# Up-projection of the experts as pairs of 64-row matmuls, ffn in eight single tiles

## The chip, the cores and the metric
One Trainium2 chip, 8 cores, each running the same program on 2 of the 16 sequences. The metric is device time in microseconds of the slowest core. The cores exchange nothing.

## The reference
A layer on x of shape 16 x 2048 x 1024: x + attention(layernorm(x)), then x + ffn(layernorm(x)). The ffn is a dense product plus a few low-rank experts, of which each row uses one.

```python
q = (x @ Mq).reshape(B, H, C, K); k = ...; v = ...        # x is layernorm(x); H = 8, K = 64
w = jax.nn.softmax(jnp.einsum('bhik,bhjk->bhij', q, k) * SCALE, axis=2)
out = jnp.einsum('bhij,bhjv->bhiv', w, v)
...
base = jnp.einsum('bcd,od->bco', x, W)                    # 1024 x 1024
proj = _l2norm(xf @ Wp.T + bp, axis=1)                    # 256 wide
lw = jax.nn.softmax(proj @ simn * scale, axis=1)          # 4 experts of rank 1, 2, 4, 8
ret = jnp.where(jnp.arange(E)[None, :] == jnp.argmax(lw, axis=1)[:, None], lw, 0.0)
l = jnp.stack([(x @ Wd.T) @ Wu.T for Wd, Wu in zip(downs, ups)], axis=2)
return base + jnp.sum(ret[..., None] * l, axis=2)
```

## The kernel before
A core works through 16 blocks of 256 rows. The blocks are software-pipelined: slot t computes the scores of block t, the keys, queries and values of block t+1, the attention output of block t-1, and the second layernorm, the gates and the ffn of block t-2. In a slot TensorE runs 16 scores, each of two pairs of 64-row matmuls, and the other work stands between them in a fixed order. All of that other work but the attention output goes through two PSUM banks (ps_m) in strict turns, set by the list TURNS; a tile may be written once the tile two turns before it has been read out. The ffn of a block is four tiles of 512 columns, and each tile holds two groups of eight main matmuls with one up matmul behind them, whose input gT comes from the gates. After the last slot a tail handles block 14's ffn and all of block 15's second half.

Of the kernel before, what the change touches and what calls it, by code (L numbers as in the profile page):

```python
# [17 lines left out]
DT = 8  # L18
# [16 lines left out]
def host_prep(inp):  # L35
    x = inp["L0_attn_x"]
    w = {}
    w["wq"] = _wtile(inp["L0_attn_Mq"], 512)
    w["wk"] = _wtile(inp["L0_attn_Mk"], 512)
    w["wv"] = _wtile(inp["L0_attn_Mv"], 1024)  # L40
    w["wwt"] = _wtile(np.ascontiguousarray(inp["L0_ffn_W"].T), 1024)
    down = np.zeros((15, D), dtype=np.float32)
    up = np.zeros((128, D), dtype=np.float32)
    seen = [0, 0, 0, 0]
    for col, e in enumerate(COL_E):
        down[col] = inp[f"L0_ffn_Wd{e}"][seen[e]]
        up[col] = inp[f"L0_ffn_Wu{e}"][:, seen[e]]
        seen[e] += 1
    pd = np.concatenate([inp["L0_ffn_Wp"], down], axis=0)
    w["wpd"] = _wtile(np.ascontiguousarray(pd.T), 271)  # L50
    w["wup"] = up
    w["wpn"] = np.ascontiguousarray(
        inp["L0_ffn_Wp"].reshape(2, 128, D).transpose(1, 0, 2).reshape(128, 2 * D))
    simx = inp["L0_ffn_sim"][:, list(COL_E)]
    w["simx"] = np.ascontiguousarray(
        simx.reshape(2, 128, 15).transpose(1, 0, 2).reshape(128, 30))
    brow = np.zeros((128, PN), dtype=np.float32)
    brow[0:2, 0:256] = inp["L0_ffn_bp"]
    w["brow"] = brow
    bcol = np.zeros((128, 2, 128), dtype=np.float32)  # L60
    bcol[:, :, 0:2] = inp["L0_ffn_bp"].reshape(2, 128).T[:, :, None]
    w["bcol"] = bcol.reshape(128, 256)
    w["tempw"] = np.ascontiguousarray(
        np.broadcast_to(inp["L0_ffn_temp"].reshape(1, 1), (128, 1)))
    w["identc"] = np.eye(128, dtype=np.float32)
    e0 = np.zeros((128, 128), dtype=np.float32)
    e0[0:2, :] = 1.0
    w["rows2"] = e0
    cst = np.zeros((128, 32), dtype=np.float32)
    cst[:, 0:30] = np.tile(4.0 - np.array(COL_E, dtype=np.float32), 2)  # L70
    cst[0, 30] = 1.0
    cst[1, 31] = 1.0
    w["cst"] = cst

    in_maps = []
    for c in range(NCORES):
        m = dict(w)
        for ib in range(NB):
            xb = x[NB * c + ib]
            m[f"xn{ib}"] = np.ascontiguousarray(xb)  # L80
            m[f"xt{ib}"] = np.ascontiguousarray(
                xb.reshape(8, 256, 8, 128).transpose(3, 0, 2, 1).reshape(128, 16384))
        in_maps.append(m)
    return in_maps


def unlay(yb):
# [2 lines left out]

TURNS = ("ST", "K0", "K1", "Q0", "Q1", "U0", "U1", "U2", "R1", "U3", "V0", "V1", "P0",
         "P1", "V2", "R2", "V3", "G", "F0", "F1", "F2", "F3")
END = ((NBLK, "ST"), (NBLK, "P0"), (NBLK, "P1"), (NBLK, "G"), (NBLK, "F0"),
       (NBLK, "F1"), (NBLK, "F2"), (NBLK + 1, "ST"), (NBLK, "F3"), (NBLK + 1, "P0"),
       (NBLK + 1, "P1"), (NBLK + 1, "G"))


# [18 lines left out]
def build_program():  # L118
# [28 lines left out]
    with ctx:  # L147
# [129 lines left out]
        def bank(t, name):  # L277
            return ps_m[use[t, name][0]]
# [31 lines left out]
        def sync_prog(e):  # L310
# [42 lines left out]
            def store(t):  # L353
                b = t - 2
                if not is_block(b):
                    return
                read_out(e, t, "F2")
                read_out(e, t, "F3")
                c0 = (b % 8) * 2048
                e.dma_start(dr[f"y{b // 8}"].ap()[:, c0:c0 + 2048], x2[b % 2][:]  # L360
                            ).then_inc(y_out[b % 2], 16)
# [78 lines left out]
        def tensor_prog(e):  # L440
# [137 lines left out]
                         ).then_inc(p_g, 1)  # L578

            def ffn(t, u):  # L580
                b = t - 2
                if not is_block(b):
                    return
                if b == 0 and u == 0:
                    e.wait_ge(W["wwt"], 16)
                    e.wait_ge(W["wup"], 16)
                free_bank(e, t, f"F{u}")
                out = bank(t, f"F{u}")
                for o in range(2):
                    ot = 2 * u + o  # L590
                    for d in range(DT):
                        w0 = d * 1024 + ot * 128
                        e.matmul(out[:, o * 256:(o + 1) * 256], wwt[:, w0:w0 + 128],  # L593
                                 h2[:, d * 256:(d + 1) * 256],
                                 start=(d == 0), stop=False)
                    if u == 0 and o == 0:
                        read_out(e, t, "G")
                    mm = e.matmul(out[:, o * 256:(o + 1) * 256],  # L598
                                  wup[:, ot * 128:(ot + 1) * 128], gT[:],
                                  start=False, stop=True)  # L600
                mm.then_inc(p_f, 1)

            def prep_norm():
                e.wait_ge(d_pp, 1)
# [28 lines left out]
                             h2[:, d * 256:(d + 1) * 256], start=(d == 0), stop=False)  # L633

            def last_up(ot):
                e.matmul(last_bank(ot)[:, 0:256], wup[:, ot * 128:(ot + 1) * 128], gT[:],
                         start=False, stop=True).then_inc(p_y, 1)

            def slot(t):
                scores(t, 0)  # L640
                statistics(t)
                keys(t, 0)
                scores(t, 1)
                output(t, 0, 2)
                keys(t, 1)
                scores(t, 2)
                output(t, 2, 2)
                queries(t, 0)
                scores(t, 3)
                output(t, 4, 2)  # L650
                queries(t, 1)
                scores(t, 4)
                output(t, 6, 2)
                values(t, 0)
                scores(t, 5)
                output(t, 8, 2)
                values(t, 1)
                scores(t, 6)
                output(t, 10, 3)
                project(t, 0)  # L660
                scores(t, 7)
                output(t, 13, 3)
                project(t, 1)
                scores(t, 8)
                values(t, 2)
                output(t, 16, 2)
                scores(t, 9)
                values(t, 3)
                output(t, 18, 2)
                scores(t, 10)  # L670
                output(t, 20, 5)
                scores(t, 11)
                gates(t)
                output(t, 25, 5)
                scores(t, 12)
                output(t, 30, 2)
                ffn(t, 0)
                scores(t, 13)
                ffn(t, 1)
                scores(t, 14)  # L680
                ffn(t, 2)
                scores(t, 15)
                ffn(t, 3)

            e.wait_ge(d_c, 4)
            keys(-1, 0)
# [44 lines left out]
            output(t, 16, 16)  # L731
            gates(t)
            ffn(t, 0)
            ffn(t, 1)
            ffn(t, 2)
            statistics(t + 1)
            ffn(t, 3)
            project(t + 1, 0)
            project(t + 1, 1)
            e.wait_ge(a_e, 32 * NBLK)  # L740
# [14 lines left out]
        def vector_prog(e):  # L755
# [62 lines left out]
            def second_norm(t):  # L818
# [1 line left out]
                if not is_block(b):  # L820
                    return
                if b:
                    e.wait_ge(p_f, 4 * b)
                e.wait_ge(d_xo, 4 * (b + 1))
                h3 = h2.rearrange("p (a b) -> p a b", b=256)
                e.tensor_tensor(h3, x2[b % 2].rearrange("p (a b) -> p a b", b=256),
# [106 lines left out]
            def gate_down(t):  # L933
# [6 lines left out]
                e.wait_ge(d_g, 6 * (b + 1))  # L940
                if b:
                    e.wait_ge(p_g, b)
                e.tensor_tensor(gd[:, :, 0:15], win[:],
                                er[:].unsqueeze(2).broadcast_to([128, 2, 15]),
                                op=ALU.mult).then_inc(d_ge, 1)

            def gates(t):
                b = t - 2
                if not is_block(b):
                    return  # L950
                if b:
                    e.wait_ge(p_f, 4 * b)
                e.wait_ge(p_g, b + 1)
                e.tensor_copy(gT[:], bank(t, "G")[:, 0:256]).then_inc(done(t, "G"), 1)

            def add_ffn(t, u):
                b = t - 2
                if not is_block(b):
                    return
                xv = x2[b % 2][:, u * 512:(u + 1) * 512]  # L960
                e.wait_ge(p_f, 4 * b + u + 1)
                e.tensor_tensor(xv, xv, bank(t, f"F{u}")[:], op=ALU.add  # L962
                                ).then_inc(done(t, f"F{u}"), 1)

            def prep_start():
                e.wait_ge(W["simx"], 16)
# [48 lines left out]
            def slot(t):  # L1015
                sums(t)
                scale_values(t, 0)
                variance(t)
                keys(t, 0)
                scale_values(t, 1)  # L1020
                keys(t, 1)
                second_norm(t)
# [11 lines left out]
                first_apply(t + 2, 0)  # L1034
                values(t, 3)
                gate_down(t)
                first_apply(t + 2, 1)
                gates(t)
                add_attention(t, 1)
                add_ffn(t, 0)  # L1040
                add_ffn(t, 1)
                add_ffn(t, 2)
                add_ffn(t, 3)

            first_stats(0)
            first_apply(0, 0)
# [41 lines left out]
            add_attention(t, 1)  # L1088
            gates(t)
            add_ffn(t, 0)  # L1090
            add_ffn(t, 1)
            add_ffn(t, 2)
            variance(t + 1)
            second_norm(t + 1)
            second_scale(t + 1)
            add_ffn(t, 3)
            logits(t + 1, 0)
            logits(t + 1, 1)
            winner(t + 1)
# [9 lines left out]
        def scalar_prog(e):  # L1109
# [107 lines left out]
            exps(0, 20, 12)  # L1217

            for t in range(1, NBLK):
                exps(t, 0, 4)  # L1220
                second_norm(t)
                exps(t, 4, 3)
                queries(t, 0)
                exps(t, 7, 2)
                queries(t, 1)
# [43 lines left out]
```

## Time and profile before

| | us |
|---|---|
| time, median of 3 runs (lowest to highest) | 889.08 (887.66 to 889.55) |
| profiled execution, its own time | 889.74 |
| its span on the slowest core (all cores 881.3 to 888.2) | 888.2 |
| busy: TensorE / ScalarE / VectorE / GpSimd | 823.0 / 606.4 / 406.7 / 137.1 |
| main ffn matmuls L593, 960 | 121.6 |
| VectorE's addition of ffn tiles L962, 60 | 41.2 |

The busy times are of the slowest core, and instructions of one engine may overlap, so a group's sum can exceed what the engine spent on it. The chain of work that ended last lies on TensorE for 89% of the span.

### The profile page before, as it was taken

The numbers are of one execution on the slowest core, as the hardware profiler recorded it, in microseconds if no ns is written. First come the engines' busy times: TensorE is split into PE (matmuls) and PEld (weight loads), VectorE is DVE, ScalarE is ACT, GpSimd is POOL, SyncE is SP. The second block draws the span as 40 slices with busy tenths as digits, with TensorE's granted clock in tenths as the row PEclk, the third lists the DMA queues.
The fourth block names the chain that finished last, engine by engine and source line by source line (L and its number), as shares of the span: only waits on it lengthen the run. The fifth ranks groups of instructions, "written<-read, shape, count | busy, mean of one in ns | idle before, by whom it ended". The sixth has DMA issues, their size and how long they took to land.

```text
span 888.2 us, 16817 instructions; the slowest of 8 cores (881.3 to 888.2 us)
## 1 busy us (share of the span) xinstructions
PE 823.0 (93%) x5256; PEld 441.4 (50%) x5256; DVE 406.7 (46%) x720; ACT 606.4 (68%) x1284; POOL 137.1 (15%) x108
## 2 busy tenths in 40 slices
PE   0549998999999999999999999999999999998996
PEld 0324533555464646455464646455464646453565
DVE  2222332546464553545464553545464553434354
ACT  0327577777777777777777777777777777779601
POOL 0010012030201212020301212120301212121230
PEclk9868797999999999999999999999999999999998
DMA  9699103023222303123232303123232302102112
GB/s 147 131 215 156 73 19 107 13 72 108 72 107 61 120 8 118 56 72 107 73 107 72 108 13 119 49 74 105 73 107 72 108 14 86 33 19 78 49 48 95
DMA packets 48995, 72.52 MB, mean 82 GB/s; under 512 B 36240, under 2 KB 37520, under 8 KB 44304
## 3 DMA queue, kind: packets, MB, share of 16 engines
q1 hardware_dynamic: 46864, 64.28, 23.7%
q0 software_dynamic: 2048, 7.17, 5.0%
q8 instruction: 47, 0.77, 0.3%
q14 instruction: 36, 0.29, 0.1%
HBM read 49.26 MB, written 16.78 MB: 74 GB/s over the span
## 4 chain that ended last, share of the span: by engine, by line
PE 89%; DMA 3%; ACT 3%; issue 2%; DVE 1%; SPq 0%; DVEq 0%; ACTq 0%
PE ps_x L459 15%; PE ps_o L494 14%; PE ps_m L474 13%; PE ps_m L593 12%; PE ps_o L496 12%; PE ps_m L546 7%; PE ps_m L562 6%; PE ps_m L528 4%; DMA s_h1T<-s_h1tok 3%; ACT s_E L1120 2%; PE ps_m L508 2%; PE ps_m L598 1%; PE ps_m L511 1%; DMA s_xtok<-xn 1%; PE ps_m L620 0%
## 5 line engine op out<-in xcount | busy, mean ns | idle before, releaser
L1120 ACT ACTIVATE s_E<-ps_x 128x1024 bf16<-128x1024 f32 x512 | 521.1, 1022 | 198.7 <-PE ps_x L461 198.4
L494 PE MATMUL ps_o<-s_E,s_vs 128*128 128x512 bf16 x512 | 195.4, 382 | 1.2 <-DVE s_vs L799 1.1
L496 PE MATMUL ps_o<-s_E,s_vs 128*128 128x512 bf16 x512 | 194.0, 379 | 0.0
L474 PE MATMUL ps_m<-s_wv,s_h1T 128*128 128x512 bf16 x512 | 123.2, 384 | 0.1
L593 PE MATMUL ps_m<-s_h,s_wwt 128*128 128x256 bf16 x960 | 121.6, 273 | 0.0
L459 PE MATMUL ps_x<-s_qn,s_kn 64*128 64x512 bf16 x256 | 100.6, 393 | 9.0 <-ACT s_E L1120 8.1
L459 PE MATMUL ps_x<-s_qn,s_ks 64*128 64x512 bf16 x256 | 98.2, 383 | 9.1 <-ACT s_E L1120 9.0
L424 POOL TENSOR_TENSOR s_xsq<-s_x 128x1024 bf16<-128x1024 f32 x16 | 30.3, 1892 | 494.1 <-DVE s_x L888 494.1
L593 PEld LDWEIGHTS ps_m<-s_h,s_wwt 128*128 128x128 bf16 x960 | 90.4, 98 | 25.6 <-issue 12.6
L546 PE MATMUL ps_m<-s_h1T,s_wk 128*128 128x256 bf16 x512 | 68.1, 292 | 36.9 <-DMA s_h1T<-s_h1tok 36.9
L1120 ACT ACTIVATION_READ_ACCUMULATOR s_E<-ps_x 128x1 f32 x512 | 102.3, 200 | 0.0
L461 PE MATMUL ps_x<-s_qn,s_ks 64*128 64x512 bf16 x256 | 100.8, 394 | 0.0
L461 PE MATMUL ps_x<-s_qn,s_kn 64*128 64x512 bf16 x256 | 98.7, 386 | 0.0
L494 PEld LDWEIGHTS ps_o<-s_E,s_vs 128*128 128x128 bf16 x512 | 49.8, 97 | 97.6 <-issue 55.4
L781 DVE CAST s_vr<-ps_m 128x512 bf16<-128x512 f32 x64 | 44.1, 690 | 90.5 <-PE ps_m L474 90.5
L962 DVE TENSOR_TENSOR s_x<-s_x,ps_m 128x512 f32<-128x512 f32 x60 | 41.2, 687 | 94.3 <-PE ps_m L598 94.3
L474 PEld LDWEIGHTS ps_m<-s_wv,s_h1T 128*128 128x128 bf16 x512 | 47.5, 99 | 67.2 <-issue 16.1
L888 DVE TENSOR_TENSOR s_x<-s_x,ps_o 128x512 f32<-128x512 f32 x64 | 41.1, 683 | 85.9 <-PE ps_o L496 85.9
L546 PEld LDWEIGHTS ps_m<-s_h1T,s_wk 128*128 128x128 bf16 x512 | 53.2, 105 | 52.3 <-issue 38.7
L496 PEld LDWEIGHTS ps_o<-s_E,s_vs 128*128 128x128 bf16 x512 | 50.2, 98 | 42.1
L459 PEld LDWEIGHTS ps_x<-s_qn,s_kn 64*128 64x128 bf16 x256 | 23.7, 93 | 87.9 <-issue 87.8
L562 PE MATMUL ps_m<-s_h1T,s_wq 128*128 128x256 bf16 x512 | 62.6, 277 | 0.0
(112 smaller groups left out, 817.5 us busy)
## 6 DMA issues: line engine op xcount, KB each, us to landing
s_xtok<-xn SPq DMA_DIRECT2D x32, 512.0 KB, 4.5
s_x<-xt SPq DMA_DIRECT2D x16, 1024.0 KB, 5.0
y<-s_x SPq DMA_DIRECT2D x15, 1024.0 KB, 4.1
s_ks<-s_kn SPq DMA_DIRECT2D x32, 128.0 KB, 2.6
s_wv<-wv POOLq DMA_DIRECT2D x1, 2048.0 KB, 15.4
s_wwt<-wwt POOLq DMA_DIRECT2D x1, 2048.0 KB, 25.4
s_wk<-wk POOLq DMA_DIRECT2D x1, 1024.0 KB, 13.5
s_wq<-wq POOLq DMA_DIRECT2D x1, 1024.0 KB, 20.4
```

The source lines that it names most:

```text
L459: e.matmul(out[:, 0:512], lo[0:64, k0:k0 + 128], qn_[0:64, qc], start=True, stop=True)
L461: e.matmul(out[:, 512:1024], hi[64:128, k0:k0 + 128], qn_[64:128, qc], start=True, stop=True).then_inc(p_s, 1)
L474: mm = e.matmul(out[:], h1T[b % 2][:, d, tt * 128:(tt + 1) * 128], wv[:, d * 1024 + s * 512:d * 1024 + (s + 1) * 512], start=(d == 0), sto ...
L494: e.matmul(ps_o[:, 0:512], w, et[:, 0:512], start=(i % 16 == 0), stop=(i % 16 == 15))
L496: e.matmul(ps_o[:, 512:1024], w, et[:, 512:1024], start=(i % 16 == 0), stop=(i % 16 == 15)).then_inc(p_o, 1)
L546: mm = e.matmul(out[:, o * 256:(o + 1) * 256], wk[:, w0:w0 + 128], h1T[b % 2][:, d, :], start=(d == 0), stop=(d == DT - 1))
L562: mm = e.matmul(out[:, o * 256:(o + 1) * 256], wq[:, w0:w0 + 128], h1T[b % 2][:, d, :], start=(d == 0), stop=(d == DT - 1))
L593: e.matmul(out[:, o * 256:(o + 1) * 256], wwt[:, w0:w0 + 128], h2[:, d * 256:(d + 1) * 256], start=(d == 0), stop=False)
L781: e.tensor_copy(vr[b % 2][:, tt, s * 512:(s + 1) * 512], bank(t, f"{name}{u}")[:]).then_inc(done(t, f"{name}{u}"), 1)
L888: e.tensor_tensor(view, view, ps_o[:, par * 512:(par + 1) * 512].rearrange("p (k r) -> p k r", r=256), op=ALU.add).then_inc(d_xo, 1)
L962: e.tensor_tensor(xv, xv, bank(t, f"F{u}")[:], op=ALU.add).then_inc(done(t, f"F{u}"), 1)
L1120: e.activation(etile(g), ps_x[g % 2][:], AF.Exp, bias=0.0, scale=SCALE, accum_out=spart[b % 2][:, i:i + 1]).then_inc(a_e, 1)
```

## The change
The up-projection weights and the gates are written twice, at rows 0 to 14 and 64 to 78. The up matmuls of two tiles become two 64-row matmuls in the two halves of the array and stand first in their tiles, right behind a scores group. The ffn has eight tiles of 256 columns, each in a bank turn of its own, and VectorE adds them one by one. The gates go behind scores 10, the ffn and the attention output are interleaved anew, and the statistics go behind the first half of the keys.

```diff
-        up[col] = inp[f"L0_ffn_Wu{e}"][:, seen[e]]
+        up[col] = up[64 + col] = inp[f"L0_ffn_Wu{e}"][:, seen[e]]
...
-TURNS = ("ST", "K0", "K1", "Q0", "Q1", "U0", "U1", "U2", "R1", "U3", "V0", "V1", "P0",
-         "P1", "V2", "R2", "V3", "G", "F0", "F1", "F2", "F3")
+TURNS = ("K0", "ST", "K1", "Q0", "Q1", "U0", "U1", "U2", "R1", "U3", "V0", "V1", "P0",
+         "P1", "V2", "R2", "V3", "G", "F0", "F1", "F2", "F3", "F4",
+         "F5", "F6", "F7")
 END = ((NBLK, "ST"), (NBLK, "P0"), (NBLK, "P1"), (NBLK, "G"), (NBLK, "F0"),
-       (NBLK, "F1"), (NBLK, "F2"), (NBLK + 1, "ST"), (NBLK, "F3"), (NBLK + 1, "P0"),
+       (NBLK, "F1"), (NBLK, "F2"), (NBLK, "F3"), (NBLK + 1, "ST"), (NBLK, "F4"),
+       (NBLK, "F5"), (NBLK, "F6"), (NBLK, "F7"), (NBLK + 1, "P0"),
        (NBLK + 1, "P1"), (NBLK + 1, "G"))
...
             def ffn(t, u):                                   # TensorE
...
+                    read_out(e, t, "G")
                 free_bank(e, t, f"F{u}")
-                out = bank(t, f"F{u}")
-                for o in range(2):
-                    ot = 2 * u + o
+                free_bank(e, t, f"F{u + 1}")
+                w0 = u * 128
+                e.matmul(bank(t, f"F{u}")[:, 0:256], wup[0:64, w0:w0 + 128], gT[0:64, :],
+                         start=True, stop=False)
+                e.matmul(bank(t, f"F{u + 1}")[:, 0:256], wup[64:128, w0 + 128:w0 + 256],
+                         gT[64:128, :], start=True, stop=False)
+                for ot in (u, u + 1):
                     for d in range(DT):
                         w0 = d * 1024 + ot * 128
-                        e.matmul(out[:, o * 256:(o + 1) * 256], wwt[:, w0:w0 + 128],
-                                 h2[:, d * 256:(d + 1) * 256],
-                                 start=(d == 0), stop=False)
-                    if u == 0 and o == 0:
-                        read_out(e, t, "G")
-                    mm = e.matmul(out[:, o * 256:(o + 1) * 256],
-                                  wup[:, ot * 128:(ot + 1) * 128], gT[:],
-                                  start=False, stop=True)
-                mm.then_inc(p_f, 1)
+                        mm = e.matmul(bank(t, f"F{ot}")[:, 0:256], wwt[:, w0:w0 + 128],
+                                      h2[:, d * 256:(d + 1) * 256],
+                                      start=False, stop=(d == DT - 1))
+                    mm.then_inc(p_f, 1)
...
             def last_up(ot):
-                e.matmul(last_bank(ot)[:, 0:256], wup[:, ot * 128:(ot + 1) * 128], gT[:],
-                         start=False, stop=True).then_inc(p_y, 1)
+                e.matmul(last_bank(ot)[:, 0:256], wup[0:64, ot * 128:(ot + 1) * 128],
+                         gT[0:64, :], start=False, stop=True).then_inc(p_y, 1)
 
             def slot(t):                                     # TensorE
                 scores(t, 0)
+                keys(t, 0)
                 statistics(t)
-                keys(t, 0)
...
                 scores(t, 10)
+                gates(t)
                 output(t, 20, 5)
                 scores(t, 11)
-                gates(t)
-                output(t, 25, 5)
+                ffn(t, 0)
+                output(t, 25, 1)
                 scores(t, 12)
-                output(t, 30, 2)
-                ffn(t, 0)
+                ffn(t, 2)
+                output(t, 26, 1)
                 scores(t, 13)
-                ffn(t, 1)
+                output(t, 27, 5)
                 scores(t, 14)
-                ffn(t, 2)
+                ffn(t, 4)
                 scores(t, 15)
-                ffn(t, 3)
+                ffn(t, 6)
...
             gates(t)                                         # TensorE, tail
             ffn(t, 0)
-            ffn(t, 1)
             ffn(t, 2)
             statistics(t + 1)
-            ffn(t, 3)
+            ffn(t, 4)
+            ffn(t, 6)
...
             def add_ffn(t, u):                               # VectorE
...
-                xv = x2[b % 2][:, u * 512:(u + 1) * 512]
-                e.wait_ge(p_f, 4 * b + u + 1)
-                e.tensor_tensor(xv, xv, bank(t, f"F{u}")[:], op=ALU.add
-                                ).then_inc(done(t, f"F{u}"), 1)
+                for ot in (u, u + 1):
+                    xv = x2[b % 2][:, ot * 256:(ot + 1) * 256]
+                    e.wait_ge(p_f, 8 * b + ot + 1)
+                    e.tensor_tensor(xv, xv, bank(t, f"F{ot}")[:, 0:256], op=ALU.add
+                                    ).then_inc(done(t, f"F{ot}"), 1)
...
             def slot(t):                                     # VectorE
...
-                variance(t)
                 keys(t, 0)
+                variance(t)
...
                 gate_down(t)
+                gates(t)
                 first_apply(t + 2, 1)
-                gates(t)
+                add_ffn(t, 0)
+                add_ffn(t, 2)
                 add_attention(t, 1)
-                add_ffn(t, 0)
-                add_ffn(t, 1)
-                add_ffn(t, 2)
-                add_ffn(t, 3)
+                add_ffn(t, 4)
+                add_ffn(t, 6)
...
             add_ffn(t, 0)                                    # VectorE, tail
-            add_ffn(t, 1)
             add_ffn(t, 2)
             variance(t + 1)
+            add_ffn(t, 4)
             second_norm(t + 1)
+            add_ffn(t, 6)
             second_scale(t + 1)
-            add_ffn(t, 3)
```

ScalarE's second_norm moves from behind exps 3 to behind exps 4 of a slot, gate_down writes the gates into both halves of gd, and the waits that count ffn tiles count 8 per block in place of 4.

## Rows read from the trace of the kernel before

**Rows 1.** Timeline of TensorE: start us, us, engine, line, operation, out<-in, shapes, count
```profile
481.13 0.38 PE L459 MATMUL ps_x<-s_qn,s_ks 64*128 64x512 bf16 x1
...
481.44 0.39 PE L494 MATMUL ps_o<-s_E,s_vs 128*128 128x512 bf16 x1
...
496.84 1.04 PE L593 MATMUL ps_m<-s_h,s_wwt 128*128 128x256 bf16 x8
497.71 0.27 PE L598 MATMUL ps_m<-s_gT,s_wup 128*128 128x256 bf16 x1
```

**Rows 2.** Timeline of VectorE in the same slot, idle time and releaser in brackets
```profile
481.39 0.19 DVE L943 TENSOR_TENSOR s_gd<-s_win,s_er 128x30 bf16<-128x30 f32 x1 [0.24 <-DVE s_er L938]
...
498.09 0.69 DVE L962 TENSOR_TENSOR s_x<-s_x,ps_m 128x512 f32<-128x512 f32 x1 [1.92 <-PE ps_m L598]
```

**Rows 3.** Timeline of TensorE in the tail, idle time and releaser in brackets
```profile
859.84 0.27 PE L598 MATMUL ps_m<-s_gT,s_wup 128*128 128x256 bf16 x1 [0.89 <-DVE s_gT L954]
...
872.41 1.23 PE L528 MATMUL ps_m<-s_wpd,s_h 128*128 128x286 bf16 x8 [4.12 <-DVE s_h L837]
```

More of the change, by code:

```diff
@@ L356, in store @@
                     return
-                read_out(e, t, "F2")
-                read_out(e, t, "F3")
+                read_out(e, t, "F6")
+                read_out(e, t, "F7")
                 c0 = (b % 8) * 2048
@@ L583, in ffn @@
                     return
-                if b == 0 and u == 0:
-                    e.wait_ge(W["wwt"], 16)
-                    e.wait_ge(W["wup"], 16)
-                free_bank(e, t, f"F{u}")
-                out = bank(t, f"F{u}")
-                for o in range(2):
-                    ot = 2 * u + o
+                if u == 0:
+                    if b == 0:
+                        e.wait_ge(W["wwt"], 16)
+                        e.wait_ge(W["wup"], 16)
+                    read_out(e, t, "G")
+                free_bank(e, t, f"F{u}")
+                free_bank(e, t, f"F{u + 1}")
[5 more added lines that the diff above has]
+                for ot in (u, u + 1):
                     for d in range(DT):
                         w0 = d * 1024 + ot * 128
-                        e.matmul(out[:, o * 256:(o + 1) * 256], wwt[:, w0:w0 + 128],
-                                 h2[:, d * 256:(d + 1) * 256],
-                                 start=(d == 0), stop=False)
-                    if u == 0 and o == 0:
-                        read_out(e, t, "G")
-                    mm = e.matmul(out[:, o * 256:(o + 1) * 256],
-                                  wup[:, ot * 128:(ot + 1) * 128], gT[:],
-                                  start=False, stop=True)
-                mm.then_inc(p_f, 1)
+                        mm = e.matmul(bank(t, f"F{ot}")[:, 0:256], wwt[:, w0:w0 + 128],
+                                      h2[:, d * 256:(d + 1) * 256],
+                                      start=False, stop=(d == DT - 1))
+                    mm.then_inc(p_f, 1)
             def prep_norm():
@@ L822, in second_norm @@
                 if b:
-                    e.wait_ge(p_f, 4 * b)
+                    e.wait_ge(p_f, 8 * b)
                 e.wait_ge(d_xo, 4 * (b + 1))
@@ L942, in gate_down @@
                     e.wait_ge(p_g, b)
-                e.tensor_tensor(gd[:, :, 0:15], win[:],
-                                er[:].unsqueeze(2).broadcast_to([128, 2, 15]),
-                                op=ALU.mult).then_inc(d_ge, 1)
+                e.tensor_tensor(
+                    gd.rearrange("p a (b c) -> p a b c", c=64)[:, :, :, 0:15],
+                    win[:].unsqueeze(2).broadcast_to([128, 2, 2, 15]),
+                    er[:].unsqueeze(2).unsqueeze(3).broadcast_to([128, 2, 2, 15]),
+                    op=ALU.mult).then_inc(d_ge, 1)
             def gates(t):
@@ L951, in gates @@
                 if b:
-                    e.wait_ge(p_f, 4 * b)
+                    e.wait_ge(p_f, 8 * b)
                 e.wait_ge(p_g, b + 1)
@@ L1017, in slot @@
                 scale_values(t, 0)
+                keys(t, 0)
                 variance(t)
-                keys(t, 0)
                 scale_values(t, 1)
@@ L1219, in scalar_prog @@
             for t in range(1, NBLK):
-                exps(t, 0, 4)
+                exps(t, 0, 5)
                 second_norm(t)
-                exps(t, 4, 3)
+                exps(t, 5, 2)
                 queries(t, 0)
```

## The prediction

> In the steady slots TensorE bounds the kernel: its rows in the ffn stretch follow each other without idle time, so a matmul removed there is time removed, and a wait added there is time added.
>
> What goes: a 256-column matmul takes about 0.11 us [rows 1]. Eight up matmuls per block become four pairs that run side by side in the two row halves, as the scores do. That saves 4 x 0.11 = 0.44 us per slot, 6.1 us over 14 slots. Leaving a scores pair costs some 0.09 us beyond its 0.22 us of columns [rows 1]; each pair follows scores, so no such change is added there.
>
> What comes, first: the transposition of the gates moves from behind scores 11 to behind scores 10. TensorE would be there at 481.44 [rows 1], but its input is written only at 481.39 + 0.19 = 481.58 [rows 2]. With signalling and an exposed weight load I estimate 0.3 us per slot.
>
> Second: a pair needs both banks free. ffn 6 needs tile F5 read. VectorE starts on a tile 0.38 us after its last matmul starts and would take about 0.42 us for 256 columns, by 0.69 for 512 [rows 1, 2]; TensorE is back after only 0.11 + 0.10 + 0.45 us. With the load that is 0.25 us per slot. Both waits give back 14 x 0.55 = 7.7 us: the steady part loses 1.6 us.
>
> The tail is worse. There ffn 0 now waits for the gates before its first matmul, where before eight matmuls ran ahead of the 0.89 us wait [rows 3]: +0.9. ffn 2 and 6 wait for their banks, +0.7 each; F5 takes over the statistics' bank, so ffn 4 waits for three VectorE operations, +1.8. TensorE already waits there for h2 [rows 3], and h2 now has two more additions ahead of it, +0.8. Together about +5 us, so 889.1 + 1.6 + 5 = 895.7.
>
> The strongest way to not slower: both slot waits cost nothing, which leaves -6.1 + 5, 888 us.
>
> I predict 895.5 us, range 889.5 to 899.5; faster 0.12, same 0.16, slower 0.72.

## The result and the profile after

Times of undisturbed runs are used throughout; runs in which one die ran at a much lower clock are left out.

| | before | after |
|---|---|---|
| time, median | 889.55 us (5 runs) | 904.5 us (4 runs) |
| ratio, 95% interval | | 1.0171 (1.0155 to 1.0187) |
| profiled execution, its own time / span | 889.74 / 888.2 us | 904.25 / 902.7 us |
| TensorE busy | 823.0 us | 823.3 us |
| main ffn matmuls (L593, now L603) | 121.6 us | 116.8 us |
| VectorE's ffn additions (L962 x60, now L972 x120) | 41.2 us | 50.4 us |

The kernel became 15 us slower, 1.7%, clear of its interval. The busy time of TensorE hardly says so. The chain of work that ended last (each step followed back to what released it) points at VectorE in its shares by engine, and so do two groups of instructions of the page of the changed kernel (columns: busy us, mean ns; idle time ahead, releaser):

```profile
PE 75%; DVE 10%; issue 5%; DMA 3%; ACT 3%; POOL 1%; SPq 1%; DVEq 1%; ACTq 0%; POOLq 0%
...
L603 PE MATMUL ps_m<-s_h,s_wwt 128*128 128x256 bf16 x960 | 116.8, 276 | 0.0
...
L972 DVE TENSOR_TENSOR s_x<-s_x,ps_m 128x256 f32<-128x256 f32 x120 | 50.4, 421 | 120.7 <-PE ps_m L603 120.6
```

Before, that chain lay on TensorE for 89% of the span; now TensorE holds 75% of it and VectorE 10%. The shares say where to look and not what was lost: 14% of the span would be 126 us. TensorE's waits in the changed kernel name the places (columns: us in total, times, longest us):

```profile
PE ps_m L578 <- DVE s_gd L950: 6.3, 14, 1.0
PE ps_m L530 <- DVE s_h L843: 4.5, 1, 4.5
PE ps_m L596 <- DVE s_gT L963: 2.0, 1, 2.0
PE ps_m L596 <- DVE s_var L821: 1.7, 1, 1.7
PE ps_m L596 <- DVE s_x L972: 1.3, 2, 0.7
```

L578 is the transposition of the gates, in 14 slots; gd is its input, which VectorE writes. L596 is the first matmul of a pair, and its rows are all from the tail. L530 is the projection of block 15, and waits for h2 (s_h), the normalised input of that block. Before, the wait for gd was not there at all, and h2 was awaited for 4.1 us [rows 3].

Where the time lies is read from the first scores matmul of each slot. On core 7:

| stretch | before | after | difference |
|---|---|---|---|
| slot 1 | 46.07 us | 46.65 us | +0.6 |
| slots 2 to 14 | 650.04 us | 656.08 us | +6.0 |
| slot 15, to its last scores matmul | 39.95 us | 41.12 us | +1.2 |
| from there to the end of the last matmul | 48.44 us | 55.36 us | +6.9 |

So the slots lost 7.8 us and the tail 6.9. What comes ahead of slot 1 differs from core to core and run to run (93.7 to 100.4 us before, 95.3 to 100.0 after). A usual slot takes 49.71 us before (448.21 to 497.92 on core 1) and 50.15 us after (450.96 to 501.11 on core 7). The timeline of VectorE in that slot of the changed kernel shows when the gates' input is written, and that of TensorE the wait for it, then an ffn pair in the middle and the last one:

```profile
484.27 0.23 DVE L950 TENSOR_TENSOR s_gd<-s_win,s_er 128x60 bf16<-128x60 f32 x1 [0.24 <-DVE s_er L944]
```

```profile
484.01 0.38 PE L463 MATMUL ps_x<-s_qn,s_kn 64*128 64x512 bf16 x1
484.75 0.22 PE L578 MATMUL ps_m<-s_identb,s_gd 128*128 128x128 bf16 x1 [0.36 <-DVE s_gd L950]
...
490.28 0.38 PE L461 MATMUL ps_x<-s_qn,s_ks 64*128 64x512 bf16 x1
490.29 0.38 PE L463 MATMUL ps_x<-s_qn,s_kn 64*128 64x512 bf16 x1
490.50 0.27 PE L596 MATMUL ps_m<-s_gT,s_wup 64*128 64x256 bf16 x1
490.50 0.27 PE L598 MATMUL ps_m<-s_gT,s_wup 64*128 64x256 bf16 x1
490.70 1.92 PE L603 MATMUL ps_m<-s_h,s_wwt 128*128 128x256 bf16 x16
...
498.29 0.39 PE L461 MATMUL ps_x<-s_qn,s_kn 64*128 64x512 bf16 x1
...
498.60 0.37 PE L461 MATMUL ps_x<-s_qn,s_ks 64*128 64x512 bf16 x1
...
499.03 0.27 PE L596 MATMUL ps_m<-s_gT,s_wup 64*128 64x256 bf16 x1
```

The gates start 0.74 us behind the last scores pair, where work that waits for nothing starts 0.31 us behind it [rows 1]: +0.43 us. Their input is there at 484.50, 0.18 us after TensorE could have begun; the other 0.25 us are the signal and the weight load. The pair at 490.50 is as it should be: both halves start together, 0.22 us behind the scores, and the next matmul follows 0.20 us later. The last pair starts 0.43 us behind its scores (+0.20), and the two scores pairs ahead of it are 0.31 us apart instead of 0.22 (+0.09).

In the next slot, ScalarE's timeline in the changed kernel shows second_norm (L1140, L1143) between the two exponentials of one pair, and TensorE's shows what it does to scores 3:

```profile
508.61 1.02 ACT L1130 ACTIVATE s_E<-ps_x 128x1024 bf16<-128x1024 f32 x1 [1.13 <-PE ps_x L463]
...
509.62 0.50 ACT L1140 ACTIVATE s_var<-s_var,s_epsb 128x256 f32<-128x256 f32 x1
510.21 0.42 ACT L1143 ACTIVATE s_rs<-s_var 128x256 bf16<-128x256 f32 x1
510.53 1.01 ACT L1130 ACTIVATE s_E<-ps_x 128x1024 bf16<-128x1024 f32 x1
```

```profile
511.31 0.39 PE L461 MATMUL ps_x<-s_qn,s_kn 64*128 64x512 bf16 x1
...
511.77 0.37 PE L461 MATMUL ps_x<-s_qn,s_ks 64*128 64x512 bf16 x1
```

By the program a scores pair may start once the exponential two ahead of it has ended. The second pair needs the one that runs until 511.54, and so starts 0.46 us behind the first instead of 0.22: +0.24 us. The first stretch of the slot, with statistics behind the keys, takes 3.70 us (450.96 to 454.66) where it took 3.82: -0.12. With the pairs' 0.44 us off, the sum is 0.43 + 0.29 + 0.24 - 0.12 - 0.44 = +0.40, against +0.44 measured.

TensorE's timeline in the tail of the changed kernel:

```profile
867.79 0.27 PE L596 MATMUL ps_m<-s_gT,s_wup 64*128 64x256 bf16 x1 [1.97 <-DVE s_gT L963]
...
870.60 0.27 PE L596 MATMUL ps_m<-s_gT,s_wup 64*128 64x256 bf16 x1 [0.67 <-DVE s_x L972]
...
876.14 0.29 PE L596 MATMUL ps_m<-s_gT,s_wup 64*128 64x256 bf16 x1 [1.74 <-DVE s_var L821]
...
876.41 3.50 PE L603 MATMUL ps_m<-s_h,s_wwt 128*128 128x256 bf16 x16
880.58 0.27 PE L596 MATMUL ps_m<-s_gT,s_wup 64*128 64x256 bf16 x1 [0.67 <-DVE s_x L972]
...
887.24 2.07 PE L530 MATMUL ps_m<-s_wpd,s_h 128*128 128x286 bf16 x8 [4.52 <-DVE s_h L843]
```

Each of the four pairs waits, and the 16 matmuls behind the third take 3.50 us instead of 1.92. The waits are 4.6 us longer than before (1.97 - 0.89, 0.67, 1.74, 0.67, and 4.52 - 4.12), and the slower matmuls take 1.6 us more; the other 0.7 us of the tail's 6.9 were not traced to a place.

### The profile page after: what moved, and what is told of

Read it like the earlier page. It is cut to its first block, busy times and chain, and to the rows that moved or that the text cites. A ratio compares the mean times of both kernels' runs of the same rounds, so it can differ in the third digit from the quotient of the medians.

```text
span 902.7 us, 16997 instructions; the slowest of 8 cores (897.7 to 902.7 us)
## 1 busy us (share of the span) xinstructions
PE 823.3 (91%) x5256; PEld 434.9 (48%) x5256; DVE 420.4 (47%) x780; ACT 606.6 (67%) x1284; POOL 137.3 (15%) x108
## 3 DMA queue, kind: packets, MB, share of 16 engines
HBM read 49.26 MB, written 16.78 MB: 73 GB/s over the span
## 4 chain that ended last, share of the span: by engine, by line
PE 75%; DVE 10%; issue 5%; DMA 3%; ACT 3%; POOL 1%; SPq 1%; DVEq 1%; ACTq 0%; POOLq 0%
PE ps_x L461 12%; PE ps_o L496 12%; PE ps_m L603 12%; PE ps_o L498 10%; PE ps_m L476 8%; PE ps_m L548 7%; PE ps_m L564 6%; DMA s_h1T<-s_h1tok 2%; ACT s_E L1130 2%; PE ps_m L530 2%; DVE s_lm L920 2%; DVE s_x L894 2%; DVE s_win L926 1%; PE ps_m L510 1%; DVE s_vr L787 1%
## 5 line engine op out<-in xcount | busy, mean ns | idle before, releaser
L603 PE MATMUL ps_m<-s_h,s_wwt 128*128 128x256 bf16 x960 | 116.8, 276 | 0.0
L972 DVE TENSOR_TENSOR s_x<-s_x,ps_m 128x256 f32<-128x256 f32 x120 | 50.4, 421 | 120.7 <-PE ps_m L603 120.6
L603 PEld LDWEIGHTS ps_m<-s_h,s_wwt 128*128 128x128 bf16 x960 | 89.7, 98 | 23.9 <-issue 11.6
L426 POOL TENSOR_TENSOR s_xsq<-s_x 128x1024 bf16<-128x1024 f32 x16 | 30.3, 1892 | 430.6 <-DVE s_x L894 430.6
L787 DVE CAST s_vr<-ps_m 128x512 bf16<-128x512 f32 x64 | 44.1, 690 | 93.7 <-PE ps_m L476 93.7
L548 PEld LDWEIGHTS ps_m<-s_h1T,s_wk 128*128 128x128 bf16 x512 | 52.3, 105 | 55.5 <-issue 43.8
L431 POOL TENSOR_TENSOR s_xsq<-s_x 128x1024 bf16<-128x1024 f32 x16 | 30.3, 1892 | 249.5 <-DVE s_x L894 249.5
```

The costliest lines, as they stand in the source:

```text
L548: mm = e.matmul(out[:, o * 256:(o + 1) * 256], wk[:, w0:w0 + 128], h1T[b % 2][:, d, :], start=(d == 0), stop=(d == DT - 1))
L603: mm = e.matmul(bank(t, f"F{ot}")[:, 0:256], wwt[:, w0:w0 + 128], h2[:, d * 256:(d + 1) * 256], start=False, stop=(d == DT - 1))
L787: e.tensor_copy(vr[b % 2][:, tt, s * 512:(s + 1) * 512], bank(t, f"{name}{u}")[:]).then_inc(done(t, f"{name}{u}"), 1)
L972: e.tensor_tensor(xv, xv, bank(t, f"F{ot}")[:, 0:256], op=ALU.add).then_inc(done(t, f"F{ot}"), 1)
```

## Experiments

Theory A: the pairs save what they should, and the time went into waits that the new order makes, at the gates, at second_norm, at the bank of F5 and all through the tail. Rival B: eight small tiles with twice the additions and signals cost in themselves, and what is taken away at one wait comes back at the next.

### The tail put back

```diff
-       (NBLK, "F1"), (NBLK, "F2"), (NBLK, "F3"), (NBLK + 1, "ST"), (NBLK, "F4"),
-       (NBLK, "F5"), (NBLK, "F6"), (NBLK, "F7"), (NBLK + 1, "P0"),
+       (NBLK, "F1"), (NBLK, "F2"), (NBLK + 1, "ST"), (NBLK, "F3"), (NBLK + 1, "P0"),
...
-            ffn(t, 0)
-            ffn(t, 2)
+            tail_ffn(t, 0)
+            tail_ffn(t, 1)
+            tail_ffn(t, 2)
             statistics(t + 1)
-            ffn(t, 4)
-            ffn(t, 6)
+            tail_ffn(t, 3)
...
```

> The changed kernel, with the tail alone (block 14's ffn, behind the last slot) as before the change: four tiles of 512 columns, up matmul last and over all 128 rows, statistics ahead of the last tile, one addition per tile, the last one behind second_scale. For that block the second half of gd is cleared. Theory A (waits): the tail gives back the four new waits on VectorE of 1.97 - 0.89, 0.67, 1.74 and 0.67 us, the 1.6 us that 16 matmuls at the lower clock cost there and some 0.4 us of additions ahead of h2, so about 7 us: some 897 us, with all slots at 50.15 us as in the changed kernel. Rival B (small tiles cost in themselves, by more additions and signals wherever they stand): only 1/15 of the ffn is put back, so about 1 us.

Measured: 897.6 us, ratio to the kernel before 1.0095 (1.0078 to 1.0113), slots still 50.14 us. TensorE's timeline in that tail has the two waits of the kernel before again [rows 3], and no others in the ffn:

```profile
863.72 0.27 PE L619 MATMUL ps_m<-s_gT,s_wup 128*128 128x256 bf16 x1 [0.89 <-DVE s_gT L984]
...
876.30 2.07 PE L529 MATMUL ps_m<-s_wpd,s_h 128*128 128x286 bf16 x8 [4.12 <-DVE s_h L859]
```

The tail was worth 6.9 us, as theory A had it; rival B's 1 us is out. Waits and lower clock went together here and were not taken apart by an edit.

### The gates 1.3 us later

```diff
                 scores(t, 10)
+                output(t, 20, 3)
                 gates(t)
-                output(t, 20, 5)
+                output(t, 23, 2)
                 scores(t, 11)
```

> The changed kernel with one move: TensorE's transposition of the gates stands behind the third of the five attention outputs that follow scores 10, 1.3 us later, with two outputs behind it. Theory A (waits): the wait for gd of 0.36 us, some 0.43 us with the exposed weight load, is gone from 14 slots: a slot takes 49.7 us instead of 50.15, and the kernel is 6 us faster, about 898 us. Rival B (small tiles cost in themselves): the time lost to the wait comes back at the next bank turn, and the slot stays within 0.1 us of 50.15.

Measured: 898.2 us, ratio 1.0094 (1.0059 to 1.0129), 6.3 us less than the changed kernel; a slot takes 49.70 us. The interval is some 3 us wide to either side; in the profiles slots 2 to 15 are 7.3 us shorter in the median of the cores. The gates now follow an output at its own pace on TensorE, with no wait:

```profile
480.11 0.38 PE L498 MATMUL ps_o<-s_E,s_vs 128*128 128x512 bf16 x1
480.32 0.22 PE L578 MATMUL ps_m<-s_identb,s_gd 128*128 128x128 bf16 x1
...
480.43 0.38 PE L496 MATMUL ps_o<-s_E,s_vs 128*128 128x512 bf16 x1
```

Nothing came back at a later turn.

### second_norm one exponential earlier

```diff
-                exps(t, 0, 5)
+                exps(t, 0, 4)
                 second_norm(t)
-                exps(t, 5, 2)
+                exps(t, 4, 3)
```

> The changed kernel with one move: ScalarE's second_norm stands again behind the fourth exponential of a slot (exps 3) instead of the fifth. Theory A (waits): in the changed kernel the 0.9 us of second_norm between two exponentials of one pair delay the second pair of scores 3, which starts 0.46 us behind the first instead of 0.22; with it moved back that 0.24 us is gone in 14 slots, so the slot takes 49.9 us and the kernel is 3.4 us faster, about 901 us. Rival: the variance is written later than before, so second_norm would then wait for VectorE and hold up the next exponential by as much or more: no gain, or a loss.

Measured: 901.5 us, ratio 1.0145 (1.0125 to 1.0165), 3.0 us less than the changed kernel (3.3 in the profiles' slots); a slot takes 49.89 us. The two pairs of scores 3 are 0.23 us apart again on TensorE:

```profile
512.25 0.39 PE L461 MATMUL ps_x<-s_qn,s_kn 64*128 64x512 bf16 x1
...
512.48 0.38 PE L461 MATMUL ps_x<-s_qn,s_ks 64*128 64x512 bf16 x1
```

The variance is there in time for the earlier place, so the rival, a wait for VectorE, did not come about.

### The three edits together

The edit is the three diffs above in one kernel.

> The changed kernel with the three edits together: tail as before the change, the gates behind the third output after scores 10, second_norm behind exps 3. Theory A (waits): the gains add up to some 16.5 us, so about 887.5 us, and a slot takes 49.5 us, below the 49.71 of the kernel before, since the pairs' 0.44 us remain, less some 0.3 us at the last ffn pair (bank of F5 and an exponential). Rival B (small tiles cost in themselves): the slot stays above 49.71 us and the kernel above 893 us.

Measured: 887.5 us, ratio 0.9981 (0.9969 to 0.9994); a slot takes 49.46 us. With the eight small tiles, the pairs and the statistics behind the keys all kept, the kernel is a little faster than the one before. Rival B falls.

### The pairs alone undone

```diff
-                e.matmul(bank(t, f"F{u + 1}")[:, 0:256], wup[64:128, w0 + 128:w0 + 256],
-                         gT[64:128, :], start=True, stop=False)
+                e.matmul(bank(t, f"F{u + 1}")[:, 0:256], wup[0:64, w0 + 128:w0 + 256],
+                         gT[0:64, :], start=True, stop=False)
```

> The kernel with the three edits (tail, gates, second_norm), whose slots take 49.46 us, with the pairs alone undone in the slots: the up matmul of the second tile of a pair also uses rows 0 to 63, so that the two cannot run side by side; all else, waits included, stays. Theory A (the pairs save what was forecast, and only waits elsewhere hid it): each of four pairs costs 0.11 us more, less at most 0.1 us that the exponential ahead of the last scores gives back, so a slot takes 49.8 to 49.9 us and the kernel is some 5 to 6 us slower than with the three edits, about 893 us. Rival C (the pairs save little, the kernel with the three edits is fast by its order alone): slot within 0.1 us of 49.46, kernel within 1.5 us of it.

Measured: 893.2 us, ratio 1.0045 (1.0027 to 1.0062), 5.8 us more than with the three edits; a slot takes 49.87 us, +0.41. On TensorE the two matmuls now start one behind the other, and the main matmuls 0.32 us behind the first instead of 0.20:

```profile
489.26 0.27 PE L595 MATMUL ps_m<-s_gT,s_wup 64*128 64x256 bf16 x1
489.38 0.27 PE L597 MATMUL ps_m<-s_gT,s_wup 64*128 64x256 bf16 x1
489.58 1.92 PE L602 MATMUL ps_m<-s_h,s_wwt 128*128 128x256 bf16 x16
```

So the pairs do save what was forecast, and rival C falls.

### The bank of F5 read out earlier

```diff
                 for ot in (u, u + 1):
-                    xv = x2[b % 2][:, ot * 256:(ot + 1) * 256]
+                    n = 32 if ot == 5 else 256
+                    xv = x2[b % 2][:, ot * 256:ot * 256 + n]
                     e.wait_ge(p_f, 8 * b + ot + 1)
-                    e.tensor_tensor(xv, xv, bank(t, f"F{ot}")[:, 0:256], op=ALU.add
+                    e.tensor_tensor(xv, xv, bank(t, f"F{ot}")[:, 0:n], op=ALU.add
```

> The kernel with the three edits (tail, gates, second_norm) with VectorE's addition of tile F5 cut to 32 of its 256 columns in the slots, which leaves the other columns of that tile without the ffn; its bank is so read out some 0.2 us earlier. Theory A (the last pair waits for that bank): the pair behind scores 15 starts 0.22 us behind the last scores pair instead of 0.43, the slot takes 49.25 us instead of 49.46, and the kernel is 3 us faster, about 884.5 us. Rival D (the late start there is not the bank but the exponential ahead of it, which holds the last scores pair 0.09 us): the start stays at 0.4 us and the slot at 49.4 us or more.

Measured: the slot takes 49.26 us, -0.20, as theory A had it; the kernel 886.2 us, ratio 0.9971 (0.9959 to 0.9984), only some 1.3 us less than with the three edits. On VectorE the addition of F5 is shorter, and on TensorE the last pair starts 0.24 us behind its scores:

```profile
490.92 0.19 DVE L995 TENSOR_TENSOR s_x<-s_x,ps_m 128x32 f32<-128x32 f32 x1 [0.45 <-PE ps_m L602]
```

```profile
490.75 0.39 PE L460 MATMUL ps_x<-s_qn,s_kn 64*128 64x512 bf16 x1
...
491.06 0.37 PE L460 MATMUL ps_x<-s_qn,s_ks 64*128 64x512 bf16 x1
...
491.30 0.27 PE L595 MATMUL ps_m<-s_gT,s_wup 64*128 64x256 bf16 x1
```

The bank was the cause; the 0.09 us at the scores ahead (0.31 between the pairs) stays, as rival D's share. From slot 2 to the last scores of slot 15 the profiles are 2.3 us shorter, in the median of the cores. Part of that is missing at the end, where the stretch from the last projections to the last matmul takes 13.3 us in the median of the cores, and 12.2 with the three edits. That is TensorE's clock: over these projections and the 32 main matmuls behind them it averaged 0.67 on core 0, and they took 8.4 us; with the three edits it was 0.78 on core 3, and they took 7.3. With the three edits core 0 needs 8.25 us for them too, so the edit is not shown to lower the clock.

## Why the prediction got the direction and missed the size

The kernel took 904.5 us where 895.7 was summed up and 899.5 was the upper bound. The main cause of the 15 us is waits that the new order makes for TensorE. Read on core 7, the slots lost 7.8 us net, where the prediction had 1.6, and the stretch behind the last slot (the tail) 6.9, where it had about 5. Three edits took nearly all of this away: the tail's ffn put back as it was, the transposition of the gates 1.3 us later, and second_norm (ScalarE's part of the second layernorm) one exponential earlier. They took 6.9, 6.3 and 3.0 us off singly and 17.0 us together, down to 887.5 us; the kernel before takes 889.

The step that failed is the sum of the slots: that the pairs save 6.1 us, two waits cost 7.7, and nothing else there changes. The wait for the gates was worth 7.3 us where 4.2 was summed up, and second_norm, which the prediction put at nothing without a reason, 3.3. In the tail the step that failed is the one that added waits only, at an unchanged clock: 1.6 us of its loss came from slower matmuls. One by one:

- **TensorE bounds the slots, so what is removed there is time: right.** Four pairs in place of eight matmuls were to save 0.44 us per slot. Undoing the pairs alone, in the kernel with the three edits, cost 0.41 us per slot and 5.8 us in all. Leaving a 64-row pair of 256 columns, the next matmul starts 0.20 us behind it, where the columns alone take 0.11. The Trainium skill says in "TensorEngine Tiling (Array Packing)", section Tiling Modes, that row tiles work in parallel and that a change of the tiling mode drains TensorE. The trace agrees: both halves start at 490.50 us, and the change costs some 0.09 us.
- **The transposition of the gates waits for its input: right, too small.** 0.3 us per slot was estimated; in a usual slot the start lies 0.43 us late, 14 waits sum to 6.3 us without the weight load, and the longest is 1.0 us. Moving the gates behind three attention outputs brought the slot from 50.15 to 49.70 us and slots 2 to 15 down by 7.3 us in the profiles. Two things were too small. Signal and weight load took 0.25 us behind the end of the input, where the estimate left about 0.16. And one slot stood for all, while three of the 14 waited 0.6, 0.7 and 1.0 us.
- **The last pair waits for a bank: right.** Its second bank holds F5, the sixth of the eight ffn tiles, until VectorE has added it; 0.25 us was summed up. Cutting that addition to 32 of 256 columns took 0.20 us off the slot.
- **The step that was missing: ScalarE.** The prediction said nothing of second_norm, which the change moves by one exponential. There it stands between the two exponentials of one scores group, 0.9 us long, and holds the next scores by 0.24 us per slot; moved back, the kernel took 901.5 us, 3.0 less. ScalarE is busy for two thirds of the span and does not bound the kernel, yet by the program an exponential must end before the scores pair two behind it may start. Also missed, with small sums that are read from the traces and not tested singly: 0.09 us per slot at the last scores, 0.6 us in slot 1, which has no ffn between its closer scores, and 0.12 us per slot gained by the statistics (the sums for the layernorm) behind the keys. So the steady part, summed up as +1.6 us, came out at +7.8.
- **The tail: the waits right, the sum too small.** +0.9 us was forecast for the gates, 0.7 and 0.7 for two bank waits, 1.8 for the statistics' bank and 0.8 for h2, the input of the last projection, 4.9 us in all. The profile shows 1.97 in place of 0.89, then 0.67, 0.67 and 1.74 us, and 4.52 in place of 4.12: 4.6 us, with only the term for h2 half as large as forecast. What the sum did not hold is the clock: behind three of these waits 16 ffn matmuls took 3.50 us where 16 take 1.92, another 1.6 us. With the tail put back alone the kernel took 897.6 us, so the tail was worth 6.9 us rather than 5; where the other 0.7 us lie stays open.
- **The way to the other side**, both slot waits at no cost and so 888 us, did not happen and was not run. The kernel with the three edits takes 887.5 us, but there the loss of the tail is gone and the wait for the bank is still in, so that the two numbers are close is luck. By the terms measured here, the changed kernel without both waits would take about 895 us (904.5 less 7.3 and 2.3), an estimate.

That small tiles with twice the additions cost in themselves was tested and is not so here: the kernel with the three edits has them in every slot, and its slot takes 49.46 us against 49.71. The single terms leave nothing for them either: 49.71 less 0.41 for the pairs and 0.12 for the statistics, plus 0.20 for the bank and 0.09 at the last scores, is 49.47.

## What to carry to other kernels

When one engine is full, price a reordering by each handshake that it shortens: the finish of the input against the arrival of the full engine, on every engine that the diff moves, also by one place. A two-bank scheme that asks for both banks at once loses its overlap wherever no other work stands between two groups, so look at prologue and tail apart from the steady part. And a saving that does not show may be there all the same: undo it alone in a version with the waits removed.

## What the runs showed of the hardware

TensorE's clock fell in the tail although each of the three gaps ahead was under 2 us. Windows of the changed kernel (length, busy time of TensorE, its weight loads, VectorE, ScalarE and GpSimd with counts, granted clock, DMA share, GB/s):

```profile
865.50:872.70 7.20, 4.55 (x40) 3.35 (x38) 2.88 (x6) 0.00 (x0) 4.88 (x4) 1.00 0.00 1
872.70:876.00 3.30, 1.71 (x11) 1.02 (x10) 1.70 (x4) 0.00 (x0) 0.23 (x1) 1.00 0.00 0
876.00:880.50 4.50, 3.76 (x18) 2.39 (x18) 0.84 (x2) 0.92 (x2) 0.00 (x0) 0.62 0.00 0
```

The clock was full, 2.4 GHz, until 876 and averaged 0.62 in the next 4.5 us, so most of that stretch ran at 1.2 GHz. Ahead of it TensorE had been idle for 1.97, 0.67 and 1.74 us within 11 us. The Trainium skill, in "TensorE: Matmul & The Clock Gate", section What's actually happening, has the clock at either half or full by how busy the array has been. The two levels agree with the 3.50 and 1.92 us of 16 matmuls.

These gaps do not settle it alone. On core 3 of the same execution the waits were the same, 1.97, 0.67 and 1.74 us, and the 16 matmuls behind them took 1.92 us; on the other seven cores they took 3.43 to 3.58:

```profile
874.38 0.27 PE L596 MATMUL ps_m<-s_gT,s_wup 64*128 64x256 bf16 x1 [1.74 <-DVE s_var L821]
...
874.60 1.92 PE L603 MATMUL ps_m<-s_h,s_wwt 128*128 128x256 bf16 x16
```

From the last scores to the last matmul core 3 took 54.1 us, and six of the others 55.4 to 55.5. In the kernel before, one 0.89 us wait in the same ffn left the clock at 1.00; there it fell only behind the 4.12 us wait for h2, to 0.63 from 872.4 to 876.0 us. In the changed kernel it is low in both places, 0.62 from 876.0 to 880.5 us and 0.64 from 887.2 to 891.0.

A bank or an input that one engine has done with is not at once in use on another. In the changed kernel's tail the statistics' bank was given free by an operation that ended at 875.58 + 0.42 = 876.00 on VectorE, and TensorE's first matmul came at 876.14. The transposed gates' input, written until 484.27 + 0.23 = 484.50, was followed by a matmul at 484.75, weight load included.
